# Cross-attention in a decoder layer: where the masked way of TensorE's program lies, how the sums are turned, and where the output bias is added

## The diff under test

Three things. The instructions of the masked way, which stood as the other branch of an If behind each plain part, now stand all together behind the whole pass: a part begins with a block that reads the flag and branches either to the plain block that follows it or to the far masked block, and both go on to the next part's block. A sum job turns the 512 columns of o_sb with four transposes into a whole bank, from which VectorE picks the sums and the rows it keeps, in place of four matmuls against selection matrices; the sum jobs move from tile 5 to tile 6 of a group. The output bias is no longer a matmul of one row for each half; GpSimd adds it to the residual x1_nat, at tile 0 of group 3.

```diff
-    jobs = {(g + 1, 5): f"sum{g}" for g in range(3)}
+    jobs = {(g + 1, 6): f"sum{g}" for g in range(3)}
     jobs.update({(g, 7): f"top{g + 1}" for g in range(3)})
     if not first:
-        jobs[0, 5] = "sum3"
+        jobs[0, 6] = "sum3"
         jobs[0, 10] = "out"
...
-                  (bo_row[:, :], bo.rearrange("(a m) -> a m", a=1)), (b_rows[:, 0, :], bq.rearrange("(a m) -> a m", a=1)),
+                  (bo_sb[:, :], row_bcast(bo)), (b_rows[:, 0, :], bq.rearrange("(a m) -> a m", a=1)),
...
+            def add_bo(b):
+                pool.wait_ge(x1_loaded, b * 16 + 16)
+                pool.tensor_tensor(x1_nat[:, :, :], x1_nat[:, :, :], bo_sb[:, :].unsqueeze(1).to_broadcast([P, QT, D]), ALU.add)\
+                    .then_inc(x1_biased, 1)
...
+                    if (g, t) == (3, 0):
+                        add_bo(b)
...
             def scale(J, c, g):
-                sums = ps_d[:, 0:QT * HG].rearrange("p (t j) -> p t j", t=QT)
-                kept = ps_d[:, QT * HG:QT * HG * (DH + 1)].rearrange("p (t j d) -> p t j d", t=QT, j=HG)
+                sums = ps_d[:, SQ:].rearrange("p (t j r) -> p t j r", t=QT, j=HG)[:, :, :, DH]
+                kept = ps_d[:, 0:SQ].rearrange("p (t j r) -> p t j r", t=QT, j=HG)[:, :, :, 0:DH]
...
             def residual(J, b):
                 dve.wait_ge(d_ready, J + 1)
                 dve.wait_ge(y2_stored, b * 16)
-                dve.wait_ge(x1_loaded, b * 16 + 16)
+                dve.wait_ge(x1_biased, b + 1)
...
                 elif name[:3] == "sum":
-                    for qt in range(QT):
-                        pe.matmul(ps[:, qt * HG:(qt + 1) * HG], o_sb[:, SQ + qt * P:SQ + (qt + 1) * P], pick[:, :],
-                                  start=True, stop=True)
-                        last = pe.matmul(ps[:, QT * HG + qt * HG * DH:QT * HG + (qt + 1) * HG * DH],
-                                         o_sb[:, qt * P:(qt + 1) * P], keep[:, :, :].rearrange("p j d -> p (j d)"),
-                                         start=True, stop=True)
+                    for k in range(2 * QT):
+                        last = pe.transpose(ps[:, k * P:(k + 1) * P], o_sb[:, k * P:(k + 1) * P], ident[:, :])
...
                 elif name == "out":
                     for qt in range(QT):
-                        rows = ps[:, qt * D:(qt + 1) * D]
-                        pe.matmul(rows, ones[0:1, :], bo_row[:, :], start=True, stop=False)
-                        last = pe.matmul(rows, o_T[:, qt * P:(qt + 1) * P], wo_sb[:, :], start=False, stop=True)
+                        last = pe.matmul(ps[:, qt * D:(qt + 1) * D], o_T[:, qt * P:(qt + 1) * P], wo_sb[:, :],
+                                         start=True, stop=True)
...
-            def cycle(b, u, is_first, is_last):
-                for first, end in (((0, 0), C.LATER), (C.LATER, (G, 0))):
-                    over = first == C.LATER and not is_last
+            def parts():
+
+                for b in range(B):
+                    for k, (first, end) in enumerate((((0, 0), C.LATER), (C.LATER, (G, 0)))):
+                        yield 2 * b + k, b, b % 2, first, end, b == 0, b == B - 1
+
+            def plain_part(name, b, u, first, end, is_first, is_last):
+                over = first == C.LATER and not is_last
+                with nc.body(f"x_next_{name}", valid_engines=PE_ONLY):
                     pe.wait_ge(general_made, b + 1 + over)
                     pass_wait(pe, passed)
                     any_mask = pe.to_reg(pe.value_load((either if over else general)[u][0:1, 0:1]))
-                    with pe.If_eq(any_mask, 0):
-                        outline(b, u, first, end, is_first, is_last, False)
-                    with pe.Else():
-                        outline(b, u, first, end, is_first, is_last, True)
+                    pe.br_ne(any_mask, 0, on_true=f"x_masked_{name}", on_false=f"x_plain_{name}")
+                with nc.body(f"x_plain_{name}", valid_engines=PE_ONLY):
+                    outline(b, u, first, end, is_first, is_last, False)
+                    pe.br(f"x_next_{name + 1}")
+
+            def masked_part(name, b, u, first, end, is_first, is_last):
+                with nc.body(f"x_masked_{name}", valid_engines=PE_ONLY):
+                    outline(b, u, first, end, is_first, is_last, True)
+                    pe.br(f"x_next_{name + 1}")
...
             prologue()
-            cycles(cycle)
-            epilogue()
-
+            pe.br("x_next_0")
+            for part in parts():
+                plain_part(*part)
+            with nc.body(f"x_next_{2 * B}", valid_engines=PE_ONLY):
+                epilogue()
+                pe.br("x_over")
+            for part in parts():
+                masked_part(*part)
+            nc.switch_bb("x_over")
```

More of the change, by code:

```diff
@@ L402, in cross_pass @@
     N_PROD = len(PRODUCTS)
+    PE_ONLY = [mybir.EngineType.PE]
     NP = HG // 2
@@ L427, in cross_pass @@
         ones_bf = s.sb("ones_bf", [P, 1], BF16)
-        pick = s.sb("pick", [P, HG])
-        keep = s.sb("keep", [P, HG, DH])
         w_sb = s.sb("w_sb", [P, 2, P])
@@ L435, in cross_pass @@
         bv_sb = s.sb("bv_sb", [P, P])
-        bo_row = s.sb("bo_row", [1, P])
+        bo_sb = s.sb("bo_sb", [P, P])
         nat = s.sb("nat", [P, QT, SK])
@@ L510, in cross_pass @@
         seen_ready, fast_ready, row_ready = s.sem("seen_ready"), s.sem("fast_ready"), s.sem("row_ready")
+        x1_biased = s.sem("x1_biased")
         y2_ready = s.sem("y2_ready")
@@ L640, in prologue @@
                 load_ctx(0)
-                sp.wait_ge(made, 8)
+                sp.wait_ge(made, 6)
                 sp.wait_ge(set_dve, N_SET)
@@ L682, in _ @@
             pool.memset(ident[:, :], 0.0).then_inc(zeroed, 1)
-            pool.memset(pick[:, :], 0.0).then_inc(zeroed, 1)
-            pool.memset(keep[:, :, :], 0.0).then_inc(zeroed, 1)
-            pool.wait_ge(zeroed, 3)
+            pool.wait_ge(zeroed, 1)
             pool.affine_select(out=ident[:, :], in_=ident[:, :], compare_op=ALU.not_equal, fill=1.0,
                                base=0, pattern=[[-1, P]], channel_multiplier=1).then_inc(made, 1)
[L688 to L691, removed]
             pool.memset(ones[:, :], 1.0).then_inc(made, 1)
@@ L695, in _ @@
             pool.tensor_copy(ident_bf[:, :], ident[:, :]).then_inc(made, 1)
-            pool.wait_ge(made, 6)
+            pool.wait_ge(made, 4)
             for e in range(2):
@@ L716, in split_k @@
                 pool.tensor_tensor(k_part[2][:, keys], k_f[:, keys], k_part[1][:, keys], ALU.subtract).then_inc(k_split, 1)
+            def add_bo(b):
+                pool.wait_ge(x1_loaded, b * 16 + 16)
+                pool.tensor_tensor(x1_nat[:, :, :], x1_nat[:, :, :], bo_sb[:, :].unsqueeze(1).to_broadcast([P, QT, D]), ALU.add)\
+                    .then_inc(x1_biased, 1)
             def prologue():
-                pool.wait_ge(made, 8)
+                pool.wait_ge(made, 6)
                 rest_q(0, front_prepared)
@@ L1194, in prologue @@
                 pe.sem_inc(applied, RING)
-                pe.wait_ge(made, 6)
+                pe.wait_ge(made, 4)
                 for name in PREPARE:
@@ L1205, in prologue @@
                     if name == "f0":
-                        pe.wait_ge(made, 8)
+                        pe.wait_ge(made, 6)
                     if name[0] == "f":
```

## What the kernel has to compute

```python
q = _split_heads(query @ wq_k + wq_b, H)
k = _split_heads(key_in @ wk_k + wk_b, H)
v = _split_heads(value @ wv_k + wv_b, H)
logits = jnp.einsum('bhqd,bhkd->bhqk', q, k) / jnp.sqrt(jnp.asarray(dh, q.dtype))
neg = (1.0 - mask.astype(q.dtype)) * -1000000000.0
logits = logits + neg[:, None, :, :]
attn = jax.nn.softmax(logits, axis=-1)
attn = attn * group_prob[:, None, :, :]
out = jnp.einsum('bhqk,bhkd->bhqd', attn, v)
out = out.transpose(0, 2, 1, 3).reshape(query.shape[0], -1, H * dh)
return out @ wo_k + wo_b
...
x = _layernorm(x + _L0_xattn_ref(x, ctx_1024, ctx_1024, fside_BxSxS2_0, mask_BxSxS2_ik1, ...), axis=-1)
```

## Baseline

| what | before |
|---|---|
| median time | 2558.07 us |
| the profiled execution, its own time | 2554.49 us |
| its span | 2552.9 us |
| TensorE matmul busy (PE) | 2153.8 us, 84% |
| VectorE busy (DVE) | 1743.2 us, 68% |
| GpSimd busy (POOL) | 1505.7 us, 59% |
| ScalarE busy (ACT) | 1401.9 us, 55% |
| mean granted clock of TensorE | 0.927 of full speed |
| first scores of the cross-attention start | 217.4 us |
| its last sums' jobs start | 2250.2 us |

### Profiler output for the unedited kernel

How to read it: one execution, slowest core, us unless ns; L and a number is a source line. 1 busy time by engine, 2 the same in 40 slices (tenths; PEclk the granted TensorE clock), 3 DMA queues, 4 the chain that set the end, 5 groups by cost and what they waited for, 6 DMA issues and landing times. The chain is left out here.

```text
span 2552.9 us, 44548 instructions
## 1 busy us (share of the span) xinstructions
PE 2153.8 (84%) x16250; PEld 841.2 (33%) x16250; DVE 1743.2 (68%) x3045; ACT 1401.9 (55%) x2578; POOL 1505.7 (59%) x712
## 2 busy tenths in 40 slices
PE   8467888888888888888888888888888888869998
PEld 4222232323222322222223232323232322237776
DVE  6425767676767676767676767676767676548886
ACT  3114565656665656566656565656565655534443
POOL 0204767676767676767676767677777676710000
PEclk9557999999999999999999999999999999989999
DMA  1222222222212121222221212222222120020000
GB/s 53 68 54 81 67 60 70 60 69 59 71 57 71 57 71 58 68 60 71 58 71 58 70 57 68 58 67 62 68 62 69 44 67 21 6 54 18 12 8 13
DMA packets 108558, 142.71 MB, mean 56 GB/s; under 512 B 19049, under 2 KB 84764, under 8 KB 108316
## 3 DMA queue, kind: packets, MB, share of 16 engines
q1 hardware_dynamic: 83878, 75.95, 12.2%
q10 hardware_dynamic: 23158, 59.19, 7.4%
q0 software_dynamic: 1280, 4.20, 0.4%
HBM read 76.69 MB, written 6.29 MB: 33 GB/s over the span
## 5 line engine op out<-in xcount | busy, mean ns | idle before, releaser
L733 POOL TENSOR_TENSOR x_weights<-x_weights,x_gate_T 128x1024 f32<-128x1024 f32 x576 | 1350.5, 2361 | 640.0 <-ACT x_weights L867 639.3
L917 DVE TENSOR_REDUCE x_top<-x_ps_m 128x2 f32<-128x800 f32 (+1 forms) x1024 | 1013.7, 990 | 621.3 <-PE x_ps_m L1079 618.9
L867 ACT ACTIVATE x_weights<-x_ps_s 128x512 f32<-128x512 f32 x1664 | 903.3, 596 | 720.2 <-PE x_ps_s L1095 714.0
L1112 PE MATMUL x_ps_o<-x_weights,x_values 128*32 128x512 f32 x6656 | 928.0, 631 | 24.1 <-ACT x_o_sb L825 21.5
L1079 PE MATMUL x_ps_m<-x_k_aug,x_q_aug 57*128 57x400 bf16 (+1 forms) x2048 | 374.3, 350 | 178.1 <-DVE x_top L917 175.4
L1095 PE MATMUL x_ps_s<-x_q_aug,x_k_aug 60*128 60x256 bf16 x3328 | 336.7, 281 | 87.6 <-issue 73.2
L1095 PEld LDWEIGHTS x_ps_s<-x_q_aug,x_k_aug 60*128 60x128 bf16 x3328 | 112.8, 95 | 689.7 <-issue 344.8
L1050 DVE TENSOR_TENSOR x_weights<-x_weights,x_ps_g 128x1024 f32<-128x1024 f32 x256 | 309.8, 1210 | 18.8 <-ACT x_weights L867 18.8
L1079 PEld LDWEIGHTS x_ps_m<-x_k_aug,x_q_aug 57*128 57x128 bf16 x2048 | 104.5, 96 | 447.6 <-DVE x_top L917 398.2
L1112 PEld LDWEIGHTS x_ps_o<-x_weights,x_values 128*32 128x32 f32 x6656 | 135.2, 110 | 199.7 <-issue 123.0
L1372 POOL DMA_DIRECT2D out_dram<-moe_res x8 | 6.1, 758 | 285.5 <-DVE moe_res L1593 285.5
(11 more groups left out here) (193 smaller groups left out, 1618.4 us busy)
## 6 DMA issues: line engine op xcount, KB each, us to landing
x_k_aug<-x_k_part SPq DMA_DIRECT2D x896, 52.0 KB
x_nat<-in_mask_BxSxS_ik_dram ACTq DMA_DIRECT2D x16, 1601.0 KB, 6.7
x_nat<-in_fside_BxSxS_dram ACTq DMA_DIRECT2D x16, 1601.0 KB, 9.1
x_ctx_nat<-in_ctx_dram SPq DMA_DIRECT2D x16, 768.0 KB
x_q_aug<-x_q_part SPq DMA_DIRECT2D x224, 32.0 KB
x_q_aug<-x_top_part SPq DMA_DIRECT2D x192, 2.0 KB
wav_xin<-in_x_dram SPq DMA_DIRECT2D x8, 256.0 KB, 2.8
x_dram<-wav_x POOLq DMA_DIRECT2D x8, 256.0 KB, 2.5
```

Source lines behind the costliest of these rows:

```text
L733: pool.tensor_tensor(w[:, :, 0:SQ], w[:, :, SQ:], gate_T[:, t, :].unsqueeze(1).to_broadcast([P, HG, SQ]), ALU.mult)\
L867: act.activation(w[:, 2 * e:2 * e + 2, SQ:], ps_s[e][:, :].rearrange("p (h q) -> p h q", h=2), ACT.Exp).then_inc(exp_ready, 1)
L917: dve.tensor_reduce(top4[:, :, :].rearrange("p (e i) h -> p e i h", e=2)[:, :, j * QT + qt, part], ps_m[:, :, 0:PART[part]], AX_X, ALU.max ...
L1112: last = pe.matmul(ps_o[32 * j:32 * j + 32, :], values[u][:, t, (DH + 1) * h:(DH + 1) * h + 32], ring(u, g, t)[:, place, :], start=(t == 0 ...
```

## Expected

The prediction took TensorE to set the pace of the cross-attention, idle 73.2 us at seams. It summed 70 (seams) + 13 (bias) + 5 (sums) = 88 us, so 2558 - 88 = 2470 us, range 2454 to 2494 us.

## On the chip

New time over old: 0.9414, so faster.

The changed kernel takes 2406.6 us (median of 4 runs, 2402.34 to 2410.44) against 2557.76 us; the ratio is 0.9414, with a 95% interval of 0.9387 to 0.9442. That is 151 us less, where 88 us were forecast, and outside the forecast range of 2454 to 2494 us.

The account below looks back on a forecast made before the run.

Parts of the forecast that it names:

- The seam: Between two parts of a cross-attention pass: TensorE's 31 idle gaps come from jumping over masked code; removing it saves 70 us.
- the first seam: Same wait, flag read and compare but no masked way to jump over just before; its first scores start without idle.
- The rival: At the seams: flag read and conditional branch cause the gap, which stays; about 2565 us; slower given 0.03.
- the clock: TensorE in the cross-attention: when denser, it may lose a little clock; no size was given.
- The bias: Output jobs: dropping two bias matmuls, twice a batch, saves 13 us of TensorE; GpSimd has slack for the addition.
- The sums: Sum jobs: four transposes save 16 to 19 us, mostly not counted because the top job may wait; 5 us counted.

## Looking back

### Why the prediction was wrong

**The cause of the measured outcome.** The kernel became 151 us faster for two reasons of about equal weight. TensorE no longer stands idle for 2.4 us at each of the 31 seams between parts (73.2 us), nor behind the last part (2.4 us). And TensorE's clock no longer falls to half: before, it did 37 times in the cross-attention, 174 us in all; after, not once behind the start of the pass. Four groups of matmuls that nobody touched (those that apply the weights, the sweeps, the scores, and the turning of the gate) became 66 us less busy. The rest comes to only 12 us: 17 us saved in output jobs and 27 us in sum jobs, against a new wait of 34.5 us, and two other waits that changed by 5 us less and 2 us more.

**The ledger.** From first to last scores the pass became 153.6 us shorter. 73.2 us of idle, 66 us of clock, 17 us for output jobs, 27 us for sums, less 34.5 us of new waiting, plus 4.7 us less waiting for VectorE's maxima, less 2.4 us more waiting for ScalarE's exponentials ahead of the scores, give 151 us. The remaining 3 us are not placed; smaller groups of matmuls ran at the better clock too.

**The seam, right.** The forecast put the gap down to the jump over the masked code and counted 70 us. With the layout changed alone the gap was gone and the kernel took 2459.2 us, 0.9627 of before. The forecast argued from the first seam, which has no such jump ahead of it and no idle; that alone would not have shown it, as TensorE had waited 1.09 us for maxima just before, in which time a read may hide. The rival, that the flag's read and the conditional branch are the gap, was refuted: with them left in place at every seam and only the jump gone, no gap was left, and eight more reads and branches at each seam, all to near targets, brought 3.4 us of idle together, not 19 us. In the changed kernel each plain part still ends in an unconditional branch to the next instruction, and shows no gap. The queue that fetches instructions moved 170 packets before, 185 with the old layout and the new jobs, and 126 to 128 in every kernel without far jumps. The Trainium skill's "Runtime: NRT & Kernel Launch" says in "Instruction fetch mechanics" that a taken branch to a page of instructions outside the two that are held must wait for that page to be fetched. The traces agree: 170 packets and 73.2 us of gaps before, 126 packets and none after.

**The step that failed: the clock.** The forecast said that a denser TensorE may lose a little clock. It was the other way, and by 66 us; this term was missing from the sum, and it is as large as the whole miss of 63 us. The profile of before had it: a mean clock of 0.96 in the pass of a kernel on one core, and apply matmuls that took 1.93 us in place of 1.07 us around a seam. Their mean over the kernel was 631 ns; with no falls it turned out to be 605 ns. What brings the falls was shown by the runs. Pauses bring falls: with only the flag read again at each seam the changed kernel had 31 falls at 31 pauses and took 2559.1 us, 152 us more; in one execution, of 2586.3 us, there were 106.7 us of idle, and the four groups were 71 us busier than in the changed kernel. Jobs of thin matmuls, with short waits ahead of them, bring them too: with the layout changed alone 21 falls stayed, each right behind a sum job of matmuls with 4 and 32 columns. With the old sums put back into the changed kernel there were 14, again each behind such a job; with the new transposes in the old place there was one. By the busy time of the four unchanged groups, of the 66 us the layout alone gave 33 us; in that layout the removal of the bias gave 11 us more, and the sums the last 22 us. Why the same sum job brings a fall at one place and none at two others is not shown. The Trainium skill's "TensorE: Matmul & The Clock Gate" puts it, in "What's actually happening", as "the default state is throttled, and activity releases the throttle". The trace agrees, with its 31 falls at 31 pauses. Its "Terms" reckons the penalty as the throttled time times one minus the ratio: an estimate from it is 174 x 0.5 = 87 us. The measured 66 us is less. In 26 of the 174 us before no matmul ran, which leaves half of 148, or 74 us, and the four groups are not all of the matmuls.

**The bias, right in kind, too small.** Counted were 13 us, from the bias matmuls' own durations, the low end of 32 x 0.41 to 0.48 us, which is 13 to 15 us. With the bias alone put back the kernel took 2424.0 us, 17.4 us more. Without them the output matmuls also follow each other faster: the whole job went from 1.67 to 0.54 us. That is the bias in a kernel whose clock no longer falls. In the new layout with the old sums its removal was worth 31 us (2459.2 to 2428.5 us) and took 7 of 21 falls away; all the falls there, with and without the bias, lie behind sum jobs, so how the bias raised their number stays open.

**The sums: work and wait cancel, and the rest is clock.** The forecast took 16 to 19 us of work saved, from one old job of 0.90 us, and allowed 5 us, as most would be lost to the wait of the job that turns the maxima (the top job) for the division of the sums. The work saved was more, 27 us: an old job takes 0.99 us in the mean, a new one 0.56 us. The wait came as described, 34.5 us in 61 places, and 8 us of it came back from the wait for maxima, so that work and waits cancel. But with the old sums the kernel took 2428.5 us, 22 us more, since the old jobs bring the clock down: the same step fails here. The wait comes from the move to tile 6 alone: with the transposes at tile 5 the kernel took 2389.3 us, 17 us less than the change as made.

**Not additive.** The layout alone gives a ratio of 0.9627, the new sums and bias alone 0.9957; their product is 0.9586, and the whole is 0.9414. As long as the far jumps stay, the new jobs come with a longer gap (94.8 us against 73.2 us), nearly all of it at the seams behind which the sum job was moved, and the pauses keep bringing the clock down, 24 times.

### What to carry to other kernels

Where a program chooses between two ways at run time, lay the rare way behind everything, so that the usual one is read straight on; look for idle put down to "issue" at the same place of every round. Before pricing a pause or a thin job of TensorE, read the granted clock of that stretch and the durations of the same matmul elsewhere: if it ever falls, a pause costs its own length and half-speed work behind it, and the sum needs a term for that. When a job shares a PSUM bank with the next one, place it where the engine that empties the bank is free: here the other place was worth 17 us.

### What the runs showed of the hardware that was not expected

- A job of eight instructions with 4 and 32 columns, 0.91 to 1.01 us in which the profile counts TensorE as busy, with waits of 0.3 to 0.9 us ahead of it, was followed by a fall of the clock to 0.50 at 21 of its 63 places in one kernel and at 14 in another; four transposes of 128 columns in the same place, 0.58 us, had one fall in all. The busy share doesn't foretell the clock.
- With all code near, a branch to the next instruction costs TensorE nothing that shows, and eight further reads of a flag with their branches added 0.43 us of idle each in the mean. A jump over the other copy of a part left 2.4 us of idle on average, up to 3.0 us, and 3.5 us on average at the seams where the sum job had been moved behind the jump.
- In turn with matmuls of one row, fp32 output matmuls of 128 columns let the next matmul start only every 0.42 us; two of them without the others took 0.54 us together.
